# A convolution, attention and mixture-of-experts kernel on one core: first loads cut in two, the experts' first block spread over free buffers, table steps moved apart, one expert block less

## Chip, core and metric

One core of a Trainium2 chip. The metric is the device time of one execution in microseconds (us). The program's engines are TensorE (PE in the rows; PEld is its weight load), VectorE (DVE), ScalarE (ACT), GpSimd (POOL) and SyncE (SP, which here only issues DMAs).

## What is computed

```python
x = _L0_conv_ref(x, ...)              # x: 16 images, 128 channels, 32 x 32
t = _to_tokens(x)                     # 16 x 1024 tokens of 128
t = t + _L1_attn_ref(_ln_t(t))        # softmax(q q^T / sqrt(128)) q over the 1024 tokens of an image
t = t + _L1_ffn_ref(_ln_t(t), ...)
x = _from_tokens(t, x)
```

The convolution part is: a 1x1 convolution to 256 maps, a 5x5 Gaussian pooling of their exponentials and the logarithm of it, a shift of every map by a fraction of a pixel, a gate (sigmoid of a normalised second 1x1 convolution), a 1x1 convolution back to 128 channels, the input added, a batch norm and a relu. The last part sends each of the 16384 tokens to the two best of 8 experts (a router of 8 logits), and an expert is

```python
h = gelu(xe @ W1[e] + b1[e]);  y = h @ W2[e] + b2[e]      # 128 -> 512 -> 128
out = weight_1 * y_first + weight_2 * y_second
```

## The kernel before, in words

Each engine has its own program, written out by hand; engines meet at semaphores only (`wait_ge`, `then_inc`). In order of time:

**Conv stage.** `convs` runs 4 groups of 8 tiles (a tile is 4 rows of 4 images, 512 columns). ScalarE's `gather` casts a tile to a high part, POOL's `cols_left` subtracts it for the low part, TensorE's `conv` makes 6 matmuls for the gate (L1653) and 12 for the maps (L1661). ScalarE's `copy_gate` (L892) copies the gate tile to one of two buffers, and SP stores it to HBM (L614). A buffer is filled again only when its earlier store has landed (`gate_stored`). SP's queue holds all input loads and these stores in one line: weights, sigma, the first 4 images (2 MB), six small tensors, the next 4 images, then stores, and behind the second store of group 0 and of group 1 one more load of 2 MB (`load_x`).

**Operators, gate, batch norm.** They are not touched.

**Attention.** `images` runs steps b = -1 to 18, one image a step with neighbours overlapped; a step has eight parts j. TensorE computes `scores` and `context`. In step b image b-2 is routed: POOL scatters its rows to a table in HBM (L829), 16 indirect DMAs for an image.

**Experts.** A block is 256 rows of one expert. There are 136 blocks (`FFN_BLOCKS`): 128 full ones and 8 for what is left over of each expert. In the steps b = 16, 17 and 18 of `images` the blocks 0 to 23 are woven in, one with each j (`woven`); `blocks` runs the rest. For block i:

- SP loads 256 rows (L687), four buffers ahead (`RING`);
- TensorE's `ffn(i)` does the up matmuls of block i-1 (12, L1896), the transposes of block i (2, L1905), the down matmuls of block i-2 (16, L1914);
- ScalarE's `gelus` casts the transposed rows (L1032) and applies gelu for block i-1 (L1040);
- VectorE's `experts` splits the weights in two (L1577 to L1581), splits the rows (L1588) and adds the bias to the result of block i-2 (L1595), into one of four buffers `y_rows`;
- POOL's `give` stores that result with two indirect DMAs (L863). VectorE's L1595 waits for the store of four blocks earlier (`y_stored`).

In steps 17 and 18 POOL puts two scatters (L829) behind each block's stores: the rows of the last two images.

**The late table.** The first 32 blocks (`EARLY_SURE`) take their rows from the first 5 images; the table for the others is computed in `late_table` on VectorE with two helps of TensorE (`segments`, L1869 and L1874), in step b = 18, parts j = 0 to 5, which are blocks 16 to 21. Its second part is a scan: five small operations and seven dependent additions (L1527 to L1539).

```python
                if j == 2:                      # segments, TensorE
                    pe.wait_ge(seg_made, 1)
```

This wait stands ahead of the up matmuls of block 17.

**Merges.** As soon as an image's blocks are stored, its pairs are loaded, weighted, summed, transposed and written out (`merge_block` says behind which block).

## Time and profile before

| | us |
|---|---|
| median of 3 runs | 1481.15 (1477.82 to 1482.22) |
| the profiled execution | 1482.26 |
| its span in the trace | 1480.2 |
| TensorE busy | 1378.5 (93%) |
| VectorE busy | 1065.6 (72%) |
| POOL busy | 980.7 (66%) |
| ScalarE busy | 924.9 (62%) |

Times in the trace count from the start of the span. The table is an average over stages with different limits: what a change in one stage is worth has to be read from that stage's timeline, from who waits for whom. A row of a timeline is: start, duration, engine, line, operation, what is written and read, how many; in brackets the engine's idle time before it and what ended it.

### The profile page before, as it was taken

The page shows a single profiled execution, that of the slowest core. Times are in us where ns is not written, and L with a number is a line of the kernel's source. Part 1 is how long each engine was busy: PE and PEld are TensorE (multiplying, and loading weights), DVE is VectorE, ACT ScalarE, POOL GpSimd, SP SyncE. Part 2 cuts the span into 40 slices and gives each one's busy share as a digit, 9 for nine tenths or more (in the row PEclk, how much of TensorE's full clock was granted, in tenths as well). Part 3 has the DMA queues.
Part 4 walks back from the last instruction along what each step waited for, and adds up shares of the span by engine and source line. Part 5 has one row for each costly group of instructions (what it writes and reads, how often), then busy time and mean ns, then how long its engine had stood idle before and what let it go on. Part 6 is the DMA issues. An engine that isn't in the chain of part 4 may idle for free.

```text
span 1480.2 us, 35816 instructions
## 1 busy us (share of the span) xinstructions
PE 1378.5 (93%) x11400; PEld 1232.2 (83%) x11400; DVE 1065.6 (72%) x3438; ACT 924.9 (62%) x1823; POOL 980.7 (66%) x889
## 2 busy tenths in 40 slices
PE   5998999998896999999999998898999999999996
PEld 5897999997563777777777776788899999999995
DVE  6786777776575578788878838676566778776774
ACT  3565888785674666666666636454445677766664
POOL 4786888885442126777777746777777766576674
PEclk9998999999997999999999979999999999999998
DMA  7540000001862002111211100222332465544333
GB/s 282 214 185 29 0 0 0 0 0 70 315 199 74 1 2 72 61 43 64 88 39 43 39 24 32 69 81 81 94 116 81 135 203 164 174 127 154 123 112 110
DMA packets 77460, 136.82 MB, mean 92 GB/s; under 512 B 13781, under 2 KB 54237, under 8 KB 77185
## 3 DMA queue, kind: packets, MB, share of 16 engines
q1 hardware_dynamic: 57680, 91.94, 19.0%
q0 software_dynamic: 16896, 34.64, 6.8%
q10 hardware_dynamic: 2736, 8.39, 1.4%
q8 instruction: 79, 1.29, 0.4%
q14 instruction: 69, 0.56, 0.1%
HBM read 72.91 MB, written 63.05 MB: 92 GB/s over the span
## 4 chain that ended last, share of the span: by engine, by line
PE 73%; DVE 15%; ACT 4%; issue 3%; DMA 2%; POOL 2%; DVEq 0%; ACTq 0%; SPq 0%; POOLq 0%
PE ps L1914 15%; PE ps L1896 13%; PE ps L1674 8%; PE ps L1781 7%; PE ps L1759 6%; PE ps L1683 4%; PE ps L1731 4%; PE ps L1690 4%; PE ps L1653 3%; PE ps L1661 2%; DVE maps L1316 2%; PE ps L1905 2%; PE ps L1723 2%; DVE maps L1303 2%; DVE maps L1337 1%
## 5 line engine op out<-in xcount | busy, mean ns | idle before, releaser
L863 POOL DMA_INDIRECT expert_out<-maps x272 | 312.8, 1150 | 138.9 <-issue 90.9
L829 POOL DMA_INDIRECT routed<-maps x256 | 263.5, 1029 | 137.5 <-issue 77.1
L1914 PE MATMUL ps<-x_sb,maps 128*128 x2176 | 265.7, 275 | 3.5 <-ACT maps L1040 2.5
L1914 PEld LDWEIGHTS ps<-x_sb,maps 128*128 128x128 f32 x2176 | 253.8, 192 | 4.3 <-issue 4.3
L1896 PE MATMUL ps<-in_parts,w_parts 128*128 128x256 f32 x1632 | 231.4, 292 | 9.9 <-DVE in_parts L1588 9.4
L1896 PEld LDWEIGHTS ps<-in_parts,w_parts 128*128 128x128 f32 x1632 | 206.3, 193 | 11.8 <-DVE in_parts L1588 11.0
L1040 ACT ACTIVATE maps<-ps,maps 128x256 f32<-128x256 f32 x544 | 213.9, 483 | 0.0
L1759 PE MATMUL ps<-maps 128*128 128x512 f16 x768 | 190.1, 385 | 1.7 <-DVE maps L1311 1.4
L1032 ACT CAST in_parts<-ps 128x256 fp32r<-128x256 f32 x136 | 50.6, 372 | 191.4 <-PE ps L1905 191.3
L978 ACT ACTIVATE maps<-ps,small 128x1024 f32<-128x1024 f32 x96 | 106.6, 1111 | 86.6 <-PE ps L1759 86.6
L1674 PE MATMUL ps<-x_sb 128*128 128x128 f32 x1024 | 137.8, 279 | 3.9 <-DVE x_sb L1192 3.9
L1674 PEld LDWEIGHTS ps<-x_sb 128*128 128x128 f32 x1024 | 126.6, 195 | 5.0 <-DVE x_sb L1192 4.8
L1781 PEld LDWEIGHTS ps<-maps 128*128 128x128 f32 x1024 | 123.9, 194 | 6.6 <-ACT maps L978 1.3
L1759 PEld LDWEIGHTS ps<-maps 128*128 128x128 f16 x768 | 73.5, 99 | 66.2 <-issue 3.9
L1781 PE MATMUL ps<-maps 128*128 128x128 f32 x1024 | 126.9, 278 | 1.3 <-DVE maps L1337 1.3
L1595 DVE TENSOR_TENSOR maps<-ps,maps 128x256 f32<-128x256 f32 x136 | 57.6, 423 | 79.0 <-PE ps L1914 71.6
L1781 PEld LDWEIGHTS ps<-work,maps 128*128 128x128 f16 x1536 | 90.2, 98 | 27.9 <-issue 15.7
L1781 PE MATMUL ps<-work,maps 128*128 128x128 f16 x1536 | 96.1, 219 | 12.6 <-DVE maps L1316 11.3
L1577 DVE CAST w_parts<-x_sb 128x512 fp32r x136 | 60.2, 443 | 49.7 <-issue 44.0
L1581 DVE TENSOR_TENSOR w_parts<-x_sb,w_parts 128x512 fp32r<-128x512 f32 x136 | 93.5, 687 | 0.0
L1192 DVE TENSOR_TENSOR x_sb<-ps,chan_rows 128x512 f32<-128x512 f32 x64 | 44.3, 691 | 57.1 <-PE ps L1683 57.0
L767 POOL TENSOR_TENSOR x_sb<-dist,chan_rows 128x512 f32<-128x512 f32 x64 | 68.2, 1065 | 25.1 <-PE ps L1674 25.1
(232 smaller groups left out, 2832.6 us busy)
## 6 DMA issues: line engine op xcount, KB each, us to landing
x_sb<-routed SPq DMA_DIRECT2D x136, 136.0 KB, 2.2
maps<-expert_out SPq DMA_DIRECT2D x15, 1024.0 KB, 6.1
maps<-gate_conv SPq DMA_DIRECT2D x27, 512.0 KB, 3.5
x_sb<-in_x SPq DMA_DIRECT2D x6, 2048.0 KB, 10.2
gate_conv<-maps SPq DMA_DIRECT2D x16, 512.0 KB, 2.8
gate_conv<-x_sb SPq DMA_DIRECT2D x16, 512.0 KB, 2.6
out<-x_sb ACTq DMA_DIRECT2D x15, 512.0 KB, 5.7
expert_out<-maps POOLq DMA_INDIRECT x272
```

What stands on the lines that cost most here:

```text
L767: nc.gpsimd.tensor_tensor(quad(op_x[:, s]), over(dist), spread(off_x, i), ALU.subtract).then_inc(shift_x, 1)
L829: nc.gpsimd.indirect_dma_start(out=routed, out_offset=bass.IndirectOffsetOnAxis(ap=place_u[:, 1 - s, i:i + 1], axis=0), in_=route_rows[:, ...
L863: nc.gpsimd.indirect_dma_start(out=expert_out, out_offset=bass.IndirectOffsetOnAxis(ap=y_to[:, to, a:a + 1], axis=0), in_=y_rows[:, slot, ...
L978: nc.scalar.activation(e_row(j), ps[:, 2 * (j % 2):2 * (j % 2) + 2, :].rearrange("p a n -> p (a n)"), ACT.Exp, bias=small[:, 13:14], scale ...
L1040: nc.scalar.activation(hid[:, s, m, :], up_bank(s, m), ACT.Gelu, bias=biases[:, (r - 1) % RING, m:m + 1]).then_inc(gelu_done, 1)
L1577: nc.vector.tensor_copy(w1_parts[:, s, 0, :], weights[:, 0:HIDDEN]).then_inc(w1_high, 1)
L1581: nc.vector.tensor_tensor(w1_parts[:, s, 1, :], weights[:, 0:HIDDEN], w1_parts[:, s, 0, :], ALU.subtract).then_inc(w1_taken, 1)
L1674: ins = nc.tensor.matmul(ps[:, bank, cols], data[:, cols], operator[:, cols], start=True, stop=True)
L1759: ins = nc.tensor.matmul(ps[:, 2 * (j % 2) + k, :], left[:, s, j * P:(j + 1) * P], right[:, s, k * BANK:(k + 1) * BANK], start=right is le ...
L1781: ins = nc.tensor.matmul(ps[:, 4 + k, t * P:(t + 1) * P], left[:, n * P:(n + 1) * P], right, start=j == t == 0, stop=j == BLOCKS - 1 and t ...
L1896: ins = nc.tensor.matmul(up_bank(s, m), w1_parts[:, s, left, m * P:(m + 1) * P], in_parts[:, s, right, :], start=left == right, stop=left ...
L1914: ins = nc.tensor.matmul(ps[:, 1, (s * SUB + a) * P:(s * SUB + a + 1) * P], hid[:, s, m, a * P:(a + 1) * P], w2[:, ds(e, 1), m * P:(m + 1) ...
```

## The change

1. SP loads rows 0 to 7 of the first four images first (0.5 MB, semaphore `x_loaded[0]`), then weights and sigma, then the rest (1.5 MB, `x_reloaded[0]`). ScalarE's casts of the weights and VectorE's splits of them come before the work on sigma; the two exponentials of it come behind ScalarE's first gather. Tiles 2 to 7 of group 0 wait for the rest.
2. `FFN_BLOCKS` is 135. Eight experts' remainders of a total that is a whole number of blocks need at most 7 blocks more.
3. The two `in_parts` buffers and the two `w1_parts` buffers change places in memory. TensorE transposes block 0 ahead of the last two contexts (`turn_rows`), ScalarE casts it and VectorE does the whole `experts(0)` after the last but two context steps instead of after the last, and VectorE does it ahead of `tail_rows`.
4. The parts of `late_table` lie at blocks 17, 18, 20, 22, 24, 26, ahead of the addition of the results on VectorE, and behind the down matmuls on TensorE.

```diff
-FFN_BLOCKS = ALL_FULL + EXPERTS
+FFN_BLOCKS = ALL_FULL + EXPERTS - 1
...
-            for name, size, at in (("w1_parts", HIDDEN, 0), ("in_parts", TOK, HIDDEN)))
+            for name, size, at in (("in_parts", TOK, 0), ("w1_parts", HIDDEN, TOK)))
...
+        TABLE_PARTS = (17, 18, 20, 22, 24, 26)
...
+            def load_first_rows(y0, y1, done):
+                part = x_sb[:, 0:PER * TOKENS].rearrange("p (b n) -> p b n", n=TOKENS)
+                sp.dma_start(part[:, :, y0 * SIDE:y1 * SIDE],
+                             d["x"][0:PER].rearrange("b c n -> c b n")[:, :, y0 * SIDE:y1 * SIDE]).then_inc(done, 16)
+
+            load_first_rows(0, 8, x_loaded[0])
             sp.dma_start(w_att[:, :], d["w_att"]).then_inc(wts_loaded, 16)
             sp.dma_start(w_pre[:, :], d["w_pre"]).then_inc(wts_loaded, 16)
             sp.dma_start(sigma[:, :], d["sigma"]).then_inc(wts_loaded, 16)
-            load_x(0, 0, PER, x_loaded[0])
+            load_first_rows(8, SIDE, x_reloaded[0])
...
-                    sp.wait_ge(y_stored[r], 16 * SUB * blocks // RING)
+                    sp.wait_ge(y_stored[r], 16 * SUB * len(range(r, blocks, RING)))
...
-            act.wait_ge(norm_exp, 1)
-            nc.scalar.activation(tmp_row[:, :], sigma[:, :], ACT.Exp).then_inc(norm_exp, 1)
-            nc.scalar.activation(norm[:, :], sigma[:, :], ACT.Exp, scale=4.0).then_inc(norm_exp, 1)
...
             act.wait_ge(dist_made, 1)
+            act.wait_ge(wts_loaded, 16 * N_WTS)
...
+                if g == 0 and isinstance(t, int) and t == 0:
+                    norm_exps()
...
             def gelus(i, r, runs):
-                if isinstance(i, int) and i == 0:
-                    act.wait_ge(ctx_step, IMAGES * BLOCKS)
-                    nc.scalar.preload_act_table(ACT.Gelu)
+                if i == 0:
+                    act.wait_ge(ctx_step, IMAGES * BLOCKS - 2)
                 if runs(i):
...
+                if i == 0:
+                    act.wait_ge(ctx_step, IMAGES * BLOCKS)
+                    nc.scalar.preload_act_table(ACT.Gelu)
...
                 for j in range(BLOCKS):
+                    if j == 0 and b == IMAGES:
+                        experts(0, 0, lambda q: q >= 0)
                     if j == 0 and runs(b - 2):
                         tail_rows()
...
-                    woven(b, j, experts)
-                    if isinstance(b, int) and b == IMAGES + 2:
-                        late_table(j)
+                    if j > 0 or b != IMAGES:
+                        woven(b, j, experts)
...
                 merge(i)
+                late_table(i)
                 if runs(i - 2):
                     q, s, slot = i - 2, r % 2, (r - 2) % RING
...
                         elif j == 0:
+                            pe.wait_ge(exp_done, IMAGES * BLOCKS - 1)
+                            turn_rows(0, 0)
                             context(q, 1 - s, BLOCKS - 2)
                             context(q, 1 - s, BLOCKS - 1)
...
-                if j == 2:
+                if j == TABLE_PARTS[2]:
                     pe.wait_ge(seg_made, 1)
...
-                if runs(i):
...
+                if runs(i) and i != 0:
+                    turn_rows(i, r)
...
                     ins.then_inc(down_done, 1)
+                segments(i)
```

How instructions move, at three places. First ScalarE at the program's start (`w_in` holds both weights, `chan_rows` sigma and its exponentials, `x_parts` the gathered tile). Before:

```order
L876 ACTIVATE chan_rows<-chan_rows 128x256 [waits norm_exp]
L877 ACTIVATE chan_rows<-chan_rows 128x256
L883 CAST w_att_parts<-w_in 128x256 [waits dist_made]
L883 CAST w_pre_parts<-w_in 128x256
L900 CAST x_parts<-x_sb 128x512 [waits x_loaded0]
L900 CAST x_parts<-x_sb 128x512
```

After:

```order
L886 CAST w_att_parts<-w_in 128x256 [waits wts_loaded,dist_made]
L886 CAST w_pre_parts<-w_in 128x256
L911 CAST x_parts<-x_sb 128x512 [waits x_loaded0]
L890 ACTIVATE chan_rows<-chan_rows 128x256 [waits norm_exp]
L891 ACTIVATE chan_rows<-chan_rows 128x256
L911 CAST x_parts<-x_sb 128x512
```

The two exponentials went from the front to between the first two gathers.

Second, TensorE at the seam: the ranks of image 15 (bf16, `maps` 128x8), the contexts 6 and 7 of the last image (the first 128x128 x8, the second x24), the first experts. Before:

```order
L1797 MATMUL ps<-maps 128x8
L1781 MATMUL ps<-maps 128x128 x8
L1781 MATMUL ps<-work,maps 128x128 x24
L1905 MATMUL ps<-ident,x_sb 128x128 x2
L1896 MATMUL ps<-in_parts,w_parts 128x256 x12
```

After:

```order
L1816 MATMUL ps<-maps 128x8
L1902 MATMUL ps<-ident,x_sb 128x128 x2
L1800 MATMUL ps<-maps 128x128 x8
L1800 MATMUL ps<-work,maps 128x128 x24
L1924 MATMUL ps<-in_parts,w_parts 128x256 x12
```

The transposes of block 0 moved ahead of both contexts.

Third, VectorE around the scan of the late table (`w_parts` and `in_parts` are the split weights and rows of a block, `ps` in the one with 128x256 the result of a block). Before:

```order
L1588 TENSOR_TENSOR in_parts<-ps,in_parts 128x256
L1595 TENSOR_TENSOR maps<-ps,maps 128x256
L1527 COPY maps<-maps 128x8
L1528 TENSOR_TENSOR maps<-maps 128x96
L1530 SCALAR_TENSOR_TENSOR maps<-maps 128x104
L1532 TENSOR_TENSOR maps<-maps 128x96
L1535 TENSOR_SCALAR maps<-maps 128x1
L1539 TENSOR_TENSOR maps<-maps 128x104 x7
```

After:

```order
L1606 TENSOR_TENSOR in_parts<-ps,in_parts 128x256
L1543 COPY maps<-maps 128x8
L1544 TENSOR_TENSOR maps<-maps 128x96
L1546 SCALAR_TENSOR_TENSOR maps<-maps 128x104
L1548 TENSOR_TENSOR maps<-maps 128x96
L1551 TENSOR_SCALAR maps<-maps 128x1
L1555 TENSOR_TENSOR maps<-maps 128x104 x7
L1614 TENSOR_TENSOR maps<-ps,maps 128x256
```

The scan stands ahead of the addition of the results of block i-2 (L1595, now L1614), no longer behind it.

## Rows read from the trace of the kernel before

**Rows 1.** Windows (per engine busy us and count, granted clock, DMA share, GB/s); timeline, TensorE.

```profile
1082.00:1458.00 376.00, 376.00 (x3288) 376.00 (x3287) 272.10 (x769) 243.47 (x662) 255.36 (x215) 1.00 0.44 138
1090.82 1.67 PE L1896 MATMUL ps<-in_parts,w_parts 128*128 128x256 f32 x12
1094.25 1.68 PE L1896 MATMUL ps<-in_parts,w_parts 128*128 128x256 f32 x12
```

**Rows 2.** Timeline of the start.

```profile
7.14 0.39 ACT L883 CAST w_att_parts<-w_in 128x256 fp32r<-128x256 f32 x1
...
10.43 1.14 ACT L900 CAST x_parts<-x_sb 128x512 fp32r<-128x512 f32 x2 [2.59 <-DMA x_sb<-in_x]
...
12.54 2.90 PE L1653 MATMUL ps<-x_parts,w_att_parts 128*128 128x512 f32 x6 [12.54 <-POOL x_parts L734]
...
20.31 0.43 SPq L595 DMA_DIRECT2D x_sb<-in_x  x1
```

**Rows 3.** Timeline of the seam between attention and experts.

```profile
950.25 2.13 DVE L1303 TENSOR_SCALAR maps<-maps 128x128 f32<-128x128 f32 x8
...
953.50 0.41 DVE L1588 TENSOR_TENSOR in_parts<-ps,in_parts 128x256 fp32r<-128x256 f32 x1
...
953.97 2.93 PE L1896 MATMUL ps<-in_parts,w_parts 128*128 128x256 f32 x12 [4.03 <-DVE in_parts L1588]
...
957.77 0.42 DVE L1588 TENSOR_TENSOR in_parts<-ps,in_parts 128x256 fp32r<-128x256 f32 x1 [0.18 <-ACT in_parts L1032]
```

**Rows 4.** Timeline at the table steps.

```profile
1024.71 1.95 PE L1914 MATMUL ps<-x_sb,maps 128*128 x16
...
1028.59 2.07 DVE L1539 TENSOR_TENSOR maps<-maps 128x104 f32<-128x104 f32 x7
...
1030.72 0.71 PE L1869 MATMUL ps<-ident,maps 128*104 128x1 f32 x6 [4.06 <-DVE maps L1539]
1031.49 2.90 PE L1896 MATMUL ps<-in_parts,w_parts 128*128 128x256 f32 x12
...
1034.61 2.02 PE L1914 MATMUL ps<-x_sb,maps 128*128 x16
...
1042.28 1.67 PE L1896 MATMUL ps<-in_parts,w_parts 128*128 128x256 f32 x12 [0.46 <-issue]
```

**Rows 5.** Groups by line on POOL from 990 to 1074 us; then its timeline.

```profile
L863 POOL DMA_INDIRECT expert_out<-maps x32 | 32.4, 1012 | 10.2 <-issue 9.1 <-DVE maps L1595 1.1
L829 POOL DMA_INDIRECT routed<-maps x32 | 31.4, 982 | 9.8 <-issue 9.5 <-DVE maps L1595 0.3
...
988.98 0.98 POOL L863 DMA_INDIRECT expert_out<-maps  x1 [0.30 <-issue]
990.74 1.40 POOL L863 DMA_INDIRECT expert_out<-maps  x1 [0.79 <-DVE maps L1595]
...
1074.05 1.02 POOL L863 DMA_INDIRECT expert_out<-maps  x1 [0.30 <-issue]
```

**Rows 6.** Waits from 949 to 1100 us (total, times, longest); timeline; windows.

```profile
DVE maps L1595 <- DMA expert_out<-maps: 7.2, 3, 2.6
...
1078.47 2.05 PE L1914 MATMUL ps<-x_sb,maps 128*128 x16 [1.22 <-ACT maps L1040]
...
1066.00:1082.00 16.00, 13.27 (x108) 12.39 (x107) 7.38 (x22) 6.21 (x17) 12.04 (x14) 1.00 0.45 139
```

**Rows 7.** DMA issues by tensor (KB each, median us to landing); windows.

```profile
w_in<-in_w_att SPq DMA_DIRECT2D x1, 128.0 KB, 2.0
...
8.00:16.00 8.00, 3.46 (x10) 2.91 (x11) 4.74 (x8) 2.25 (x4) 2.60 (x2) 1.00 1.04 401
16.00:24.00 8.00, 8.00 (x49) 7.35 (x48) 5.26 (x9) 3.92 (x8) 4.67 (x4) 1.00 0.58 204
```

**Rows 8.** Timeline at the store of a gate tile.

```profile
31.28 1.07 ACT L892 COPY maps<-ps 128x512 f32<-128x512 f32 x2 [4.17 <-DMA gate_conv<-maps]
...
34.36 2.69 PE L1653 MATMUL ps<-x_parts,w_att_parts 128*128 128x512 f32 x6 [2.34 <-POOL x_parts L734]
```

More of the change, by code:

```diff
@@ L535, in program @@
         TABLE_STEP = IMAGES - 2
+        TABLE_PARTS = (17, 18, 20, 22, 24, 26)
+        assert TABLE_PARTS[0] >= 2 * TURN and TABLE_PARTS[5] < EARLY_SURE - 4
         assert TABLE_STEP >= EARLY + 2
@@ L896, in gather @@
                     act.wait_ge(x_loaded[g], 16)
+                elif g == 0 and not isinstance(t, int):
+                    act.wait_ge(x_reloaded[0], 16)
+                if isinstance(t, int) and t == 0:
                     if g == LATE:
@@ L1111, in _ @@
             dve.wait_ge(wts_loaded, 16 * N_WTS)
+            for k, (w, parts) in enumerate(((w_att, w_att_parts), (w_pre, w_pre_parts))):
+                dve.wait_ge(w_high, k + 1)
+                nc.vector.tensor_tensor(parts[:, 1, :], w[:, :], parts[:, 0, :], ALU.subtract).then_inc(w_split, 1)
             link(nc.vector.tensor_tensor(tmp_row[:, :], sigma[:, :], sigma[:, :], ALU.mult))
@@ L1564, in experts @@
             def experts(i, r, runs):
-                if isinstance(i, int) and i == 0:
+                if i == 1:
                     dve.wait_ge(ctx_step, IMAGES * BLOCKS)
+                if i == 0:
+                    dve.wait_ge(ctx_step, IMAGES * BLOCKS - 2)
                     dve.wait_ge(tables, 1)
@@ L1858, in attend @@
                         ranks()
-                    if isinstance(b, int) and b == IMAGES + 2:
-                        segments(j)
                     woven(b, j, ffn)
             def segments(j):
-                if j == 2:
+                if j == TABLE_PARTS[2]:
                     pe.wait_ge(seg_made, 1)
@@ L1870, in segments @@
                     ins.then_inc(seg_multiplied, 1)
-                if j == 4:
+                if j == TABLE_PARTS[4]:
                     pe.wait_ge(seg_made, 3)
@@ L1876, in segments, with turn_rows @@
                     ins.then_inc(seg_multiplied, 1)
+            def turn_rows(i, r):
+                slot = r % RING
+                pe.wait_ge(in_loaded[slot], (i - slot) * (16 // RING) + 16)
+                at_least(pe, in_ready, i)
+                for a in range(SUB):
+                    ins = nc.tensor.transpose(ps[:, 0, (r % 2 * SUB + a) * P:(r % 2 * SUB + a + 1) * P],
+                                              in_rows[:, slot, a, 0:P], ident[:, :])
+                ins.then_inc(in_turned, 1)
             def ffn(i, r, runs):
@@ L1899, in ffn @@
                             ins.then_inc(up_done, 1)
-                if runs(i):
-                    slot = r % RING
-                    pe.wait_ge(in_loaded[slot], (i - slot) * (16 // RING) + 16)
-                    at_least(pe, in_ready, i)
-                    for a in range(SUB):
-                        ins = nc.tensor.transpose(ps[:, 0, (r % 2 * SUB + a) * P:(r % 2 * SUB + a + 1) * P],
-                                                  in_rows[:, slot, a, 0:P], ident[:, :])
-                    ins.then_inc(in_turned, 1)
+                if runs(i) and i != 0:
+                    turn_rows(i, r)
                 if runs(i - 2):
```

19 lines of the change are left out of this document (10 added, 9 removed).

## The prediction

> **What bounds the kernel now.** I read the windows first, then the timeline of three places, then the waits. From 1082 to 1458 us TensorE is busy in every microsecond, at the full clock [rows 1]; two successive groups of twelve "up" matmuls (L1896) start 3.43 us apart there, so a block of experts costs 3.43 us. This stretch is bound by TensorE. Three other places are not: the start, where TensorE does nothing until 12.54 us [rows 2]; the seam from attention to experts, with a gap of 4.03 us before the first block's matmuls [rows 3]; and the stretch from there to 1082 us, where TensorE stands 4.06 us for one table step and has a second stop behind it [rows 4]. The question for each is not how long TensorE stands, but what would stop it next if it did not.
>
> For the experts' first stretch the reader must look at POOL, which is on no list of bottlenecks. While attention drains, each block brings it four indirect DMAs: two that store the block's results (L863) and two that scatter the last images' rows (L829). From 990 to 1074 us it issues 32 and 32 of them, with a fixed pause of 0.30 us each [rows 5]. From the first store at 990.74 to the store that begins at 1074.05, that is 83.3 us for 16 blocks, or 5.2 us a block against TensorE's 3.43. POOL falls behind, and has no pauses but those.
>
> The results sit in a ring of four buffers (RING), so VectorE's addition for a block (L1595) may write only when the block four before it is stored. At the end of POOL's backlog that is what stops everybody: three of these additions waited 7.2 us in all for "expert_out" [rows 6], and TensorE's "down" group behind the last of them started at 1078.47. In that window TensorE is busy 13.27 of 16 us. So the moment at which the full-speed stretch begins is set by POOL's chain, and not by the table steps before it.
>
> **One block less.** Twelve up, two transposes and sixteen down matmuls go, with their share of the other engines' work. All lie in the stretch where TensorE is always busy, and all merges move one block earlier with the end, so nothing is uncovered: **-3.4 us**. Bounds: 3.3 to 3.5.
>
> **The start.** Now the first loads are two weights, sigma and then 2 MB of input; ScalarE's first cast of input starts at 10.43 and TensorE at 12.54, 2.11 us later [rows 2]. Afterwards 0.5 MB of input goes first, then the 0.39 MB of weights and sigma. At 401 GB/s [rows 7], with the 2.0 us to landing that the first weights show [rows 7] and the first issue in the first microsecond, these 0.9 MB are in by about 5.1 us. Two weight casts (0.39 us each, overlapping [rows 2]) and the same 2.11 us follow: TensorE starts at about 7.9 us, 4.6 us earlier. The two exponentials now stand between ScalarE's first and second gather, behind VectorE's reciprocal; the second tile's data is ready by about 12 us, and TensorE, whose first six of 18 matmuls took 2.90 us at the start [rows 2], needs it at about 13. They are hidden.
>
> This 4.6 us doesn't all reach the end of the conv stage. ScalarE's copy at 31.28 us waited 4.17 us for the store of gate tile 2, and TensorE stood 2.34 us behind it [rows 8]. That store lies on SP's queue behind the third input load, issued at 20.31 us [rows 2], and the queue works in order. When conv starts earlier, stores and that load are issued earlier, but before 16 us the DMA engines are already full (share 1.04) with the first two groups' inputs, which the change does not shrink. What can be won is the time that they idled: from 16 to 24 us the share was 0.58 [rows 7], so 0.42 x 8 = 3.4 us. That is the upper bound. Below, nothing: if the early stores only queue, the copy stays at 31.28. I take **-3.0 us**, near the upper end, since the queue will be full without a break from 2 us on, and a few tenths are lost in the waits of the ring of two gate buffers, which will now be felt at tiles 2 and 3 too.
> The Trainium skill, "DMA: Bandwidth & Descriptors", section Bandwidth, speaks against the cut in two: it asks for transfers of at least 1 MiB for three quarters of the peak rate. If the 0.5 MB part ran at two thirds of the rate, it would cost 0.7 us more and the whole term would be -2.3. No row here shows a load of that size on an idle queue.
>
> **The seam.** The first block's transpose and ScalarE's cast move ahead of the last contexts, and VectorE's part for it ahead of the eight scalings at L1303. VectorE worked without a pause from there to the end of the part at 953.91 [rows 3], so its first block ends about 1.8 us earlier (before the scalings of 2.13 us), and TensorE's first up group starts near 952.2 instead of 953.97. The second block does not follow: VectorE's part for it ended at 958.19 after the same sum of work, with 0.18 us of waiting in it [rows 3]. TensorE gains 1.8 us once and gives most back; some 0.5 us stay.
>
> **The table steps.** The scan (5 small operations and 7 additions, the latter alone 2.07 us [rows 4]) was waited for by TensorE at once; afterwards TensorE reads it two blocks later, behind a down group, and the steps on VectorE come before the addition of the results instead of behind it. The first stop: the down group at 1034.61 should have come 3.43 after that at 1024.71, so 6.5 us were lost, with the low clock behind the idle time (an up group of 2.90 us for one of 1.68) in it. The second: the up group at 1042.28 should have come at 1034.61 + 1.7 + 3.43 = 1039.8, so 2.5 us more. Of these 9 us about 2.4 stay (the scan is still 3 us of VectorE in one block that has some 1.6 us to spare, and the few matmuls on TensorE remain). Locally, then, 6.5 us are freed.
>
> **What becomes of it.** POOL's chain does not shorten with either. It starts at a scatter behind the last image's ranks, which the change leaves in place, and up to 989.96 us it works without waiting. At 990.74 it waited 0.79 us for VectorE's addition instead of the usual 0.30 [rows 5], and took 1.40 us over it instead of 0.98. So at most 0.5 us, or 0.9 with the longer issue, can be pulled forward, if the seam brings this addition earlier. From then on it needs its 83 us. TensorE, no longer stopped at the table, catches up with it some five blocks into the fast blocks, and the additions at L1595 wait for stores from there on, seven or so instead of three. The down group that now starts at 1078.47 keeps its distance to the end of POOL's backlog. So seam and tables together: between 0 and -0.9, I take **-0.4 us**.
>
> **Sum:** -3.4 - 3.0 - 0.4 = -6.8 us. The profiled execution took 1482.26 us (span 1480.2); it becomes 1475.5, span 1473.4. It stood 1.1 us above the median of the three runs, 1481.15; against that median I forecast **1474.3 us**. What a measurement of this kernel can tell from no change is about 0.3%, 4.4 us.
>
> **Rivals.**
> *POOL does not hold it.* If the ring absorbed the backlog, or POOL's chain started earlier with the seam, the freed 6.5 us at the tables and 0.5 us at the seam would survive: -3.4 - 3.0 - 7.0 = -13.4, 1467.7 us. For it: in the stretch before 1066 no addition waited for a store. Against it: 5.2 us a block against 3.43, and 7.2 us of such waits already now. Chance 0.1.
> *The start's gain is lost in the queue.* If stores mixed into the input loads, or the small first part, keep the gate store of tile 2 at its time, only block and seam remain: -3.8, 1477.3 us. For it: the share of 1.04 until 16 us. Against: the 3.4 us of idle queue behind it. Chance 0.18.
> *The clock falls in the stretch paced by POOL: slower than before.* TensorE will there stand 1.4 to 1.7 us in each of about seven blocks. Behind idle times of 2.34 and 4.06 us it came back at the low level, an up group taking 2.90 for 1.68 us [rows 4, 8]. If these shorter pauses do the same, a block takes 1.7 to 2 times 3.43, that is 5.9 to 6.9 us; over 5.2 it is TensorE that paces, losing up to 1.7 us in each of seven blocks, 12 us, against 6.8 won: up to +5, 1486 us. It decides once five or more blocks run at the low level. Against it: three such pauses lie in the window from 1066 to 1082, whose granted clock is 1.00 [rows 6]. Chance 0.05.
> *The table steps stop TensorE all the same.* The scan is not cut, so a wait of some 1.7 us may show on VectorE's result around block 18. It changes nothing in the sum, being in front of POOL's limit.
>
> **How the numbers follow.** The forecast has 0.65: its own range is 1473.4 (3.4 + 3.4 + 0.9 won) to 1477 (start only 1.5, seam nothing), and the median of few runs moves by 1 to 2 us. With the lost start included, 1470.5 to 1479.5 holds 8 in 10; the 1467.7 and the slower case stay outside. Faster by over 0.3% is below 1476.7: nearly all of the forecast, the first rival and a third of the second, 0.77. Within 0.3%: 0.19. Slower: 0.04.
>
> **What would show it.** Right: the first matmul near 8 us; ScalarE's wait for a gate store near tile 4 longer than 4.17 us and ending near 28 us; no wait of TensorE on the scan; VectorE's additions waiting for "expert_out" much longer than 7.2 us in all, in about seven blocks; POOL without a pause between the same pairs of stores and scatters; and the distance from the last scatter (L829) to the next down group as before, with 3.43 us less behind it. Wrong: waits on "expert_out" of 7 us or less with a shorter stretch from the last context to the full-speed part, or a granted clock below 1.00 in that stretch.

## The result, and the profile after

The changed kernel takes 1474.84 us (median of 18 runs, 1471.96 to 1479.96), the kernel before 1481.18 in as many on the same chips. The ratio is 0.9957, 95% interval 0.9947 to 0.9967: 6.3 us less, where 6.8 were forecast (1474.3). The profiled executions differ by more, 1482.26 and 1472.49; why is a part of what follows, since the change doesn't account for the last 3.5 of these 9.8 us.

Lines of the code after have moved: the convolutions' matmuls are L1672 (were L1653), ScalarE's gate copy L900 (L892), "up" L1924 (L1896), "down" L1936 (L1914), VectorE's addition of results L1614 (L1595), its part for the input L1606 (L1588), the last image's places L1437 (L1422), the scan's readers L1888 and L1893 (L1869, L1874), POOL's stores L871 (L863) and scatters L837 (L829).

The start, timeline of the changed kernel (start, duration, engine, line, what; in brackets the idle time and what ended it), against [rows 2, 8]:

```profile
6.84 0.40 ACT L886 CAST w_att_parts<-w_in 128x256 fp32r<-128x256 f32 x1 [4.75 <-DMA chan_rows<-in_sigma]
...
9.71 2.90 PE L1672 MATMUL ps<-x_parts,w_att_parts 128*128 128x512 f32 x6 [9.71 <-POOL x_parts L742]
...
21.28 1.68 PE L1672 MATMUL ps<-x_parts,w_att_parts 128*128 128x512 f32 x6 [0.89 <-POOL x_parts L742]
...
27.84 1.07 ACT L900 COPY maps<-ps 128x512 f32<-128x512 f32 x2 [2.64 <-DMA gate_conv<-maps]
...
30.93 1.66 PE L1672 MATMUL ps<-x_parts,w_att_parts 128*128 128x512 f32 x6 [0.87 <-POOL x_parts L742]
...
56.02 1.66 PE L1672 MATMUL ps<-x_parts,w_att_parts 128*128 128x512 f32 x6 [2.17 <-POOL x_parts L742]
...
111.64 2.05 PE L1702 MATMUL ps<-x_sb 128*128 128x128 f32 x8 [4.38 <-ACT x_sb L938]
```

TensorE begins at 9.71, 2.83 us earlier and not 4.6. The copy that waits for the store of a gate tile comes at 27.84, 3.44 us earlier, which in this pair of profiles is just the 3.4 us that the prediction read as idle queue time. The copy waits less than before, not longer as foretold (2.64 for 4.17). Over five profiles of each start in this study it came at 30.03 to 31.28 before and at 27.55 to 28.78 after, 2.4 us apart by the means. The last row is where the operators behind the convolutions begin. The DMA issues of the first 30 us (KB each, median us to landing) and the two windows of [rows 7] say where the first of these times comes from:

```profile
x_sb<-in_x SPq DMA_DIRECT2D x1, 512.0 KB, 3.4
w_in<-in_w_att SPq DMA_DIRECT2D x1, 128.0 KB, 3.3
w_in<-in_w_pre SPq DMA_DIRECT2D x1, 128.0 KB, 3.5
chan_rows<-in_sigma SPq DMA_DIRECT2D x1, 128.0 KB, 4.5
...
8.00:16.00 8.00, 6.29 (x25) 5.48 (x26) 7.04 (x8) 3.35 (x8) 3.27 (x3) 1.00 1.04 405
16.00:24.00 8.00, 7.11 (x48) 6.18 (x47) 7.93 (x16) 4.04 (x8) 5.71 (x6) 1.00 0.96 334
```

The first input rows land 3.4 us after their issue, close to the 2.0 of a small load and 1.3 for 0.52 MB at 401 GB/s [rows 7]. But sigma needs 4.5, and both weight casts wait for it. From 16 to 24 us the DMA engines are now nearly full (0.96 for 0.58), as foreseen.

The seam and the experts' first stretch, against [rows 3, 4, 6] and two more rows of the kernel before, the places of the last image and the last of its scatters:

```profile
949.89 0.17 DVE L1422 CAST maps<-maps 128x16 uint32<-128x16 f32 x1
...
1072.79 0.96 POOL L829 DMA_INDIRECT routed<-maps  x1 [0.30 <-issue]
```

The changed kernel:

```profile
943.80 0.17 DVE L1437 CAST maps<-maps 128x16 uint32<-128x16 f32 x1
...
947.16 2.90 PE L1924 MATMUL ps<-in_parts,w_parts 128*128 128x256 f32 x12 [3.52 <-DVE in_parts L1606]
...
952.85 1.71 PE L1924 MATMUL ps<-in_parts,w_parts 128*128 128x256 f32 x12 [0.66 <-DVE in_parts L1606]
...
1027.10 2.05 PE L1936 MATMUL ps<-x_sb,maps 128*128 x16 [1.56 <-ACT maps L1055]
...
1046.36 2.05 PE L1936 MATMUL ps<-x_sb,maps 128*128 x16 [1.25 <-ACT maps L1055]
1051.46 2.05 PE L1936 MATMUL ps<-x_sb,maps 128*128 x16 [1.25 <-ACT maps L1055]
1056.58 2.05 PE L1936 MATMUL ps<-x_sb,maps 128*128 x16 [1.27 <-ACT maps L1055]
1062.31 2.05 PE L1936 MATMUL ps<-x_sb,maps 128*128 x16 [1.96 <-ACT maps L1055]
1067.49 2.05 PE L1936 MATMUL ps<-x_sb,maps 128*128 x16 [1.49 <-DVE maps L1614]
1071.87 2.05 PE L1936 MATMUL ps<-x_sb,maps 128*128 x16 [0.69 <-DVE maps L1614]
```

The stops of 4.06 us at the scan and of 2.5 behind it are gone, and six small ones, 4.4 to 5.7 us apart (the idle times in brackets), stand in their place, with one at 1027.10 ahead of them. Who causes them is in the waits of the whole span (total, times, longest), in POOL's rows, and in the windows:

```profile
DVE maps L1614 <- DMA expert_out<-maps: 16.7, 8, 2.8
...
L837 POOL DMA_INDIRECT routed<-maps x48 | 47.5, 990 | 17.6 <-issue 13.7 <-DVE maps L1437 3.2 <-DVE maps L1614 0.6
...
1066.18 0.96 POOL L837 DMA_INDIRECT routed<-maps  x1 [0.30 <-issue]
...
1014.00:1072.00 58.00, 48.53 (x410) 46.82 (x409) 33.02 (x102) 24.77 (x68) 44.29 (x46) 1.00 0.31 97
1072.00:1448.00 376.00, 376.00 (x3285) 375.87 (x3286) 272.06 (x770) 243.22 (x660) 256.57 (x217) 1.00 0.44 139
```

VectorE's additions wait 16.7 us in eight blocks for stores, where it was 7.2 in three [rows 6], and in two more profiles with the old seam and tables, start alone and one block less alone, it was 2.5 in one block and 4.3 in two. The group of scatters (L837) is that from 943 to 1068 us: 48 of them, with 13.7 us of the same fixed pause. The last one begins at 1066.18, and the last down group that waits starts 5.69 us behind it; before, these were 1072.79 and 1078.47, 5.68 apart. From the places of the last image (943.80) to that last scatter it is 122.38 us; before, from 949.89, it was 122.90. So POOL's chain set the start of the full-speed stretch in both kernels. In this pair it is 0.5 us shorter. That is no more than profiles of one seam differ: 122.65 to 122.90 us in three with the old one, and 122.38, 123.08 and 123.17 in the changed kernel, with the loads by image and with sigma apart. TensorE idles 9.5 of the 58 us ahead of it at a granted clock of 1.00; behind it, it is full again.

### The profile page after: what moved, and what is told of

The parts are those of the page before. It is cut to its first block, busy times and chain, and to the rows that moved or that the text cites. A ratio compares the mean times of both kernels' runs of the same rounds, so it can differ in the third digit from the quotient of the medians.

```text
span 1470.7 us, 35726 instructions
## 1 busy us (share of the span) xinstructions
PE 1371.1 (93%) x11370; PEld 1224.6 (83%) x11370; DVE 1064.1 (72%) x3432; ACT 923.7 (63%) x1818; POOL 979.3 (67%) x887
## 3 DMA queue, kind: packets, MB, share of 16 engines
q8 instruction: 78, 1.28, 0.4%
## 4 chain that ended last, share of the span: by engine, by line
PE 66%; DVE 13%; POOL 7%; issue 7%; ACT 4%; DMA 2%; POOLq 0%; DVEq 0%; SPq 0%; ACTq 0%
PE ps L1936 13%; PE ps L1924 10%; PE ps L1693 8%; PE ps L1800 7%; PE ps L1778 6%; PE ps L1702 4%; PE ps L1709 4%; PE ps L1750 3%; POOL routed L837 3%; POOL expert_out L871 3%; PE ps L1680 2%; PE ps L1672 2%; DVE maps L1331 2%; PE ps L1742 2%; PE ps L1902 2%
## 5 line engine op out<-in xcount | busy, mean ns | idle before, releaser
L871 POOL DMA_INDIRECT expert_out<-maps x270 | 310.3, 1149 | 137.9 <-issue 89.3
L837 POOL DMA_INDIRECT routed<-maps x256 | 263.8, 1031 | 137.4 <-issue 76.8
L1936 PE MATMUL ps<-x_sb,maps 128*128 x2160 | 264.0, 275 | 10.2 <-ACT maps L1055 7.3
L1936 PEld LDWEIGHTS ps<-x_sb,maps 128*128 128x128 f32 x2160 | 251.7, 192 | 12.0 <-issue 12.0
L1924 PE MATMUL ps<-in_parts,w_parts 128*128 128x256 f32 x1620 | 227.9, 290 | 9.6 <-DVE in_parts L1606 9.5
L1924 PEld LDWEIGHTS ps<-in_parts,w_parts 128*128 128x128 f32 x1620 | 203.0, 192 | 11.6 <-DVE in_parts L1606 7.7
L1614 DVE TENSOR_TENSOR maps<-ps,maps 128x256 f32<-128x256 f32 x135 | 57.0, 422 | 81.6 <-PE ps L1936 64.8
L1595 DVE CAST w_parts<-x_sb 128x512 fp32r x135 | 59.8, 443 | 49.4 <-issue 44.0
## 6 DMA issues: line engine op xcount, KB each, us to landing
x_sb<-in_x SPq DMA_DIRECT2D x5, 2048.0 KB, 10.3
```

Source lines behind the costliest of these rows:

```text
L837: nc.gpsimd.indirect_dma_start(out=routed, out_offset=bass.IndirectOffsetOnAxis(ap=place_u[:, 1 - s, i:i + 1], axis=0), in_=route_rows[:, ...
L871: nc.gpsimd.indirect_dma_start(out=expert_out, out_offset=bass.IndirectOffsetOnAxis(ap=y_to[:, to, a:a + 1], axis=0), in_=y_rows[:, slot, ...
L1595: nc.vector.tensor_copy(w1_parts[:, s, 0, :], weights[:, 0:HIDDEN]).then_inc(w1_high, 1)
L1924: ins = nc.tensor.matmul(up_bank(s, m), w1_parts[:, s, left, m * P:(m + 1) * P], in_parts[:, s, right, :], start=left == right, stop=left ...
L1936: ins = nc.tensor.matmul(ps[:, 1, (s * SUB + a) * P:(s * SUB + a + 1) * P], hid[:, s, m, a * P:(a + 1) * P], w2[:, ds(e, 1), m * P:(m + 1) ...
```

## The experiments

Each kernel ran in several rounds beside the kernel before. The ratio is to that kernel, whose median was 1482.3 us in the first four experiments, 1482.05 in the next four and 1481.5 in the last two.

**The start alone.** The kernel before with the new order of loads and the new first casts only:

```diff
+            load_first_rows(0, 8, x_loaded[0])
             sp.dma_start(w_att[:, :], d["w_att"]).then_inc(wts_loaded, 16)
...
-            load_x(0, 0, PER, x_loaded[0])
+            load_first_rows(8, SIDE, x_reloaded[0])
...
-            act.wait_ge(norm_exp, 1)
+            act.wait_ge(wts_loaded, 16 * N_WTS)
```

> Only the start is changed (first rows in a transfer of their own, weights split at once); 136 blocks, tables and seam as before. Theory A (queue): the whole worth is the time that the DMA queue idled between the first input loads and the gate store, at most 3.4 us, so -2.5 to -3.5 us in the median, 0.9977 to 0.9983 of before. Theory B (clock): the shorter stops of TensorE in the conv stage also spare it one or two stretches at the low clock; then -5 to -6.5 us, 0.9956 to 0.9966, and the granted clock stays 1.00 from 34 to 48 us, where it was 0.88. Theory C (the start's gain is lost in the queue): within 1 us of before.

Measured: 1479.03 us, ratio 0.9981 (0.9969 to 0.9993), 2.8 us less by the ratio and 3.3 by the medians. That is Theory A's value. B's sign in the trace came as well, a granted clock of 1.00 from 34 to 48 us; but two kernels with the old start, one block less alone and POOL relieved, show the same 1.00 there, so it isn't the new start's doing. The first matmul came at 9.78, the operators at 113.35.

**Seam and table steps alone.** The rest of the change without the dropped block:

```diff
-        w1_parts, in_parts = (
+        in_parts, w1_parts = (
...
+        TABLE_PARTS = (17, 18, 20, 22, 24, 26)
```

> Only seam and table steps are changed; start and 136 blocks as before. Theory A (POOL's chain paces the first experts): 0 to -0.9 us, ratio 0.9994 to 1.0000; VectorE's waits on expert_out rise from 7.2 us to 13 us or more. Rival (TensorE's stops at the table are on the path): -6.5 to -7 us, ratio 0.9953 to 0.9956, and the waits on expert_out stay near 7 us.

Measured: 1482.71 us, ratio 1.0005 (0.9991 to 1.002): nothing, as A had it. VectorE's waits for stores doubled all the same (the first row; the others are from the timeline):

```profile
DVE maps L1603 <- DMA expert_out<-maps: 15.1, 6, 2.7
...
958.96 2.93 PE L1913 MATMUL ps<-in_parts,w_parts 128*128 128x256 f32 x12 [2.75 <-DVE in_parts L1595]
...
990.99 1.02 POOL L865 DMA_INDIRECT expert_out<-maps  x1 [2.67 <-DVE maps L1603]
...
1082.11 2.05 PE L1925 MATMUL ps<-x_sb,maps 128*128 x16 [1.43 <-DVE maps L1603]
```

So the stops were removed and came back as waits, and this part of the change is worth nothing by itself. The profile shows one thing more. Here the second block's up group ran at the low level (2.93 us, where the changed kernel has 1.71), POOL had to wait three times for results (the longest 2.67 us), and the last down group that waits came 132.2 us behind the last image's places (949.90), where it is 128.1 to 129.0 in three profiles with the change and 128.3 to 128.6 in three with the old seam. The new seam did not shorten POOL's chain, but POOL can be held up, here by 3 to 4 us.

**One block less alone.**

```diff
-FFN_BLOCKS = ALL_FULL + EXPERTS
+FFN_BLOCKS = ALL_FULL + EXPERTS - 1
```

> The kernel before with 135 blocks, and neither the new start nor the new seam and table steps. Theory A (every full-speed block is one period of TensorE at the end): one period of 3.43 us less, 1477.8 where the kernel before takes 1481.2, ratio 0.9977, between 0.9965 and 0.9987. Rival B (the dropped block had been hidden beside the last merges and stores, or the tail now waits for them): under 1 us less, ratio above 0.9993. Rival C (the block removes more than its period, because the last merges also start earlier by their own wait): over 5 us less, ratio under 0.9966. In the trace, A has the full-speed stretch shorter by 3.4 us and the time from the last down matmul to the end as before.

Measured: 1477.51 us, ratio 0.9981 (0.9967 to 0.9995), 2.8 us less by the ratio and 4.5 by the medians; B and C both lie outside or at the very end of the interval. In the trace, the up group behind the second table step:

```profile
1039.31 2.21 PE L1896 MATMUL ps<-in_parts,w_parts 128*128 128x256 f32 x12 [0.46 <-issue]
```

To the end (span 1473.8) it is 434.49 us; in the kernel before, from 1042.28 [rows 4] to 1480.2, 437.92. The difference is 3.43, one period, but only by chance: it holds 1.0 us from the stretch that POOL paces. From the last down group that waits to the end it is 401.7 us before and 399.3 here, 2.4 less. One reason is in the tail behind the very last down group, before and then with one block less:

```profile
1461.43 2.05 PE L1914 MATMUL ps<-x_sb,maps 128*128 x16 [0.72 <-DVE maps L1595]
```

```profile
1454.41 2.05 PE L1914 MATMUL ps<-x_sb,maps 128*128 x16 [0.72 <-DVE maps L1595]
```

To the ends at 1480.2 and 1473.8 that is 18.8 and 19.4 us. The expectation had this time unchanged, and it is 0.6 us longer. The changed kernel has 19.3 too (1451.37 to 1470.7). POOL's last store starts 5.65 us behind the last down group instead of 4.91, and the last loads follow it. The number of blocks alone does not do it, as both kernels with spread scatters further down have 135 blocks and 18.7 us. Why stays open.

By the ratios the three parts alone make -2.8, +0.7 and -2.8, in all -4.9, each with an interval of about 2 us either way (by the medians -3.3, +0.4 and -4.5); together they made -6.3.

**POOL relieved.** The kernel before, and then the same with the new seam and table steps, both with 24 of the last two images' 32 scatters left out. This leaves out part of the computation: of those two images only the first 256 of 1024 tokens go to experts, and the rest of the blocks' rows are padding.

```diff
+        KEPT = 2
...
-                    if spread:
+                    if spread and j < KEPT:
                         scatter([j])
```

> The kernel before with less work on POOL: of the last two images only the first 256 of 1024 tokens are sent to the experts (24 of 32 scatters in the first expert blocks left out; the others' results are zeros stored early by SP; spare rows tripled). Number of blocks, TensorE's work and the table steps are the same. Theory A: without POOL's backlog the waits on expert_out (7.2 us) are gone and the start of the full-speed stretch comes 3.5 to 4 us earlier than in the kernel before; the stops at the table (6.5 and 2.5 us) stay: -3 to -4 us. Rival (POOL does not pace): no change, within 1 us.

> The same lightened POOL, with the new seam and table steps. To be compared with the run light_pool. Theory A: with POOL out of the way the freed time shows: 6 to 7.5 us less than light_pool, and 9.5 to 11 us less than the kernel before; no waits on expert_out. Rival (seam and tables are worth nothing even without POOL, because the scan just stops VectorE elsewhere): within 1.5 us of light_pool.

Measured: 1478.87 us, ratio 0.998 (0.9967 to 0.9992) for the first, 3.4 us less than the kernel before; 1472.13, ratio 0.994 (0.992 to 0.996) for the second. In the first one's profile the time from the last image's places to the end is 1.7 us shorter than before (528.6 for 530.3), less than the 3.5 to 4 that were expected there. With POOL relieved, seam and tables are worth 6.7 us by the medians, 5.9 by the ratios and 7.3 in the profiles from the last image's places to the end (528.6 and 521.3); with POOL as it is they were worth nothing. Neither twin has a wait of L1595's addition for a store. That is the strongest evidence here: the same edit, and only the lightened POOL, the same in both twins, between nothing and some 6 us. The 6.5 us of the prediction's sum for "locally freed" is the right size.

**Sigma on a semaphore of its own**, on the changed kernel:

```diff
-            sp.dma_start(sigma[:, :], d["sigma"]).then_inc(wts_loaded, 16)
+            sp.dma_start(sigma[:, :], d["sigma"]).then_inc(sigma_loaded, 16)
...
+            dve.wait_ge(sigma_loaded, 16)
             link(nc.vector.tensor_tensor(tmp_row[:, :], sigma[:, :], sigma[:, :], ALU.mult))
```

> The changed kernel, where the casts of the two weights wait for the two weights' transfers and no longer for sigma's too (sigma has a semaphore of its own, and VectorE alone waits for it). In the profile of the changed kernel the casts began at 6.84 us, when sigma had landed, and the weights were there at about 5.4. Theory A (the queue of gate stores and input loads sets the end of the convolutions, not the first matmul): first matmul near 8.3 us, 1.4 us earlier, and the whole 0 to 0.4 us less than the changed kernel, ratio to the kernel before 0.9954 to 0.9958. Rival B (the first matmul sets it): 1.4 us less at the end, ratio 0.9948. Under A TensorE's stop behind the gate store near 21 us grows by what the first matmul gains.

Measured: 1475.63 us, ratio 0.9961 (0.9948 to 0.9975). The timeline:

```profile
8.96 2.90 PE L1674 MATMUL ps<-x_parts,w_att_parts 128*128 128x512 f32 x6 [8.96 <-POOL x_parts L743]
...
111.46 2.05 PE L1704 MATMUL ps<-x_sb 128*128 128x128 f32 x8 [4.37 <-ACT x_sb L939]
```

Against the changed kernel's profile the first matmul comes 0.75 us earlier (1.4 were expected) and the operators 0.18. But that the edit did this is not shown: in the six profiles of the new start in which the casts do wait for sigma, the first matmul came at 8.75 to 9.78 us, for sigma landed 3.5 to 4.5 us after its issue. One of them, from the run with spread scatters further down:

```profile
8.78 2.90 PE L1686 MATMUL ps<-x_parts,w_att_parts 128*128 128x512 f32 x6 [8.78 <-POOL x_parts L742]
```

The expected interval for the ratio was too narrow for the measurement, which can't tell A from B. The profiles speak for A: with the first matmul at 9.71, 8.96, 8.75 and 8.78 us the operators began at 111.64, 111.46, 112.25 and 114.26, no earlier for the earlier ones. A's other sign, a longer stop near 21 us, did not come (0.88 for 0.89); 0.5 of the 0.75 us were lost before it, in a second group that ran at the low level for longer (2.72 for 2.24).

**Input loads by image**, on the changed kernel: the third and fourth load of 2 MB in four transfers each, one behind every second gate store. The diff shows the loads; the loop around SP's gate stores is written out for it, and the wait for a group's input counts four transfers.

```diff
-                if isinstance(t, int) and t == 1 and g + 2 < GROUPS:
-                    load_x(g + 2, (g + 2) * PER, (g + 3) * PER, x_loaded[g + 2])
+                if t % 2 == 1 and g + 2 < GROUPS:
+                    n = (g + 2) * PER + t // 2
+                    load_x(g + 2, n, n + 1, x_loaded[g + 2])
```

> The changed kernel, with the third and fourth load of inputs cut into four transfers of one image each, one behind every second gate store, in place of one transfer of four images behind the second. Theory A (TensorE's stops of 0.87 near 31 us and 2.17 near 56 us come from the gate stores queued behind a 2 MB load, and what TensorE then loses is also the low clock that can follow a stop): both stops go or shrink under 0.4 us, the operators begin 2 to 3 us earlier than at 111.64, and the whole takes 1.5 to 4 us less than the changed kernel, 1471 to 1473, ratio to the kernel before 0.993 to 0.9947. Rival B (the bytes themselves hold the DMA engines, wherever the load stands): the stops only move to other gate stores with the same sum, within 0.7 us of the changed kernel, ratio 0.9952 to 0.9962. Rival C (the loads' last image lands too late for its group): a new wait of the input's cast at the third group, slower than the changed kernel.

Measured: 1470.53 us, ratio 0.9922 (0.9906 to 0.9938), 5 us less than the changed kernel, a little more than A gave. TensorE has no stop left between the first matmul and the operators but for 0.9 us:

```profile
PE ps L1675 <- POOL x_parts L745: 9.9, 2, 9.0
...
34.00:48.00 14.00, 14.00 (x91) 12.60 (x90) 12.23 (x21) 8.63 (x16) 11.48 (x11) 1.00 0.76 266
48.00:62.00 14.00, 14.00 (x91) 12.62 (x90) 12.39 (x21) 8.72 (x15) 11.53 (x11) 1.00 0.80 295
...
107.55 2.04 PE L1705 MATMUL ps<-x_sb 128*128 128x128 f32 x8 [4.37 <-ACT x_sb L941]
```

The same bytes, in pieces that a gate store can pass between, cost TensorE next to nothing; the operators begin 4.09 us earlier than in the changed kernel's profile, 5.0 earlier than the mean of the new start's five. So it was the large loads ahead of small stores in SP's queue that held the start, and B is out.

**Late scatters spread over the blocks**, on the changed kernel, four for three blocks behind each block's own stores, and one more image routed before the first block:

```diff
-EARLY = 5
+EARLY = 6
...
-                    if spread:
-                        scatter([j])
...
+                late_scatters(i)
```

> The changed kernel, where the last two images' 64 scatters of routing rows are no longer woven into the first images' worth of blocks 32 at a time, but issued by GpSimd four per three blocks over 24 blocks behind the blocks' own stores, and one more image is routed before the first block (EARLY 6 in place of 5), so that the blocks have sure rows for longer. Theory A (GpSimd's backlog of issues paces the blocks at about 5.2 us in place of 3.43 and swallows what the seam and the table steps free): VectorE's waits on expert_out (16.7, 8, 2.8 us) mostly go, and the whole takes 3 to 7 us less than the changed kernel, 1468 to 1472, ratio to the kernel before 0.991 to 0.994. It is bounded by the run with most late scatters left out, which took 6.7 us less than its own twin without the new seam. Rival B (the number of issues is what counts, wherever they stand): the waits come back later, no gain, ratio 0.995 to 0.9965. Rival C (one more early image delays the first block by more than its blocks give back): slower than the changed kernel.

(The scatters moved are 32, 16 for each of the last two images; the 64 of that text is a slip.) Measured: 1472.67 us, ratio 0.9933 (0.991 to 0.9957), 3.5 less than the changed kernel by the ratios. And its control, with the sixth early image and the scatters where they were:

> A control for the spread scatters: the changed kernel with one more image routed before the first block (EARLY 6 in place of 5) and its scatters left woven as they are. Theory A (the gain of the spread scatters comes from where they stand): the waits on expert_out stay near 17 us and the time within 0.15% of the changed kernel, ratio 0.994 to 0.997. Rival B (the gain came from the larger number of early images, which moves work off the blocks' stretch): waits on expert_out well under 17 us and a ratio of 0.9925 to 0.9940.

Measured: 1479.87 us, ratio 0.9988 (0.9973 to 1.0002). Neither theory had that: with the sixth image alone the kernel is some 4.6 us slower (2 to 7 by the two intervals), so that with six early images the scatters' place is worth 8 us (4 to 12) and not 3.5 (0.9933 against 0.9988). The waits, one_more_early first, then the spread scatters:

```profile
DVE maps L1614 <- DMA expert_out<-maps: 15.4, 7, 2.8
```

```profile
DVE maps L1628 <- DMA expert_out<-maps: 10.6, 5, 3.3
```

The first is as A said; the 10.6 us are more than "mostly gone". In the windows from 1010 to 1440 us TensorE's busy time shows a part of it (control, then spread scatters):

```profile
1010.00:1440.00 430.00, 419.69 (x3642) 417.79 (x3641) 302.86 (x875) 264.06 (x713) 296.91 (x262) 1.00 0.42 132
```

```profile
1010.00:1440.00 430.00, 422.10 (x3678) 420.32 (x3677) 305.31 (x882) 265.97 (x720) 298.53 (x263) 1.00 0.43 136
```

TensorE idles 7.9 in place of 10.3 us. From the last image's places to the end the two profiles are 8.1 us apart (531.5 and 523.4), like the timed runs. The control's loss I can place, but not explain: its second block ran at the low clock, the window from 950 to 960 us having 0.53 where the changed kernel had 0.87,

```profile
950.00:960.00 10.00, 8.12 (x40) 7.72 (x39) 5.14 (x18) 4.42 (x12) 7.56 (x9) 0.53 0.27 79
```

and the stretch from the first up group to the last waited down group took 4.3 us more. The sixth image isn't needed for that: seam and tables alone, with five early images, showed the same low second block and the same loss. Whether the sixth makes it more frequent, one profile doesn't say. That stays open.

**Both improvements together.**

> Both earlier edits on the changed kernel: input loads by image (ratio 0.9922 alone) and late scatters spread over the blocks (0.9933 alone), where the changed kernel has 0.9957. Theory A (the two lie in different stages and neither gives back the other's gain): the gains add, 3.5 and 2.4 thousandths less than 0.9957, so 0.9898, about 1466.5 to 1468, within 0.988 to 0.9915. Rival B (what comes earlier at the experts is lost in GpSimd's remaining backlog, as with the seam): no less than the better of the two alone, 0.992 to 0.993. In the trace A shows no stop of TensorE in the convolutions and under 11 us of waits on expert_out.

Measured: 1465.36 us (1462.41 to 1468.34), ratio 0.9892 (0.9873 to 0.9912). The gains add, as A had it, and the result is 16 us below the kernel before and some 9.6 below the changed one. The operators begin at 107.10; the additions' waits of 13.6 us are more than A's bound of 11. This is the best version of the study.

## Why the prediction was right, and where it was not

**One block, -3.4.** The period is right, the rest of the step is not quite. "All merges move one block earlier with the end, so nothing is uncovered": but the tail behind the last down group is 0.6 us longer with 135 blocks than with 136 (19.3 and 19.4 for 18.8), and 3.43 less 0.6 is 2.8. The changed kernel has 2.9 us less behind its last waiting down group than the kernel before (398.8 for 401.7), below the bound of 3.3, and the timed runs of the block alone say 2.8 (0.7 to 4.9).

**The start, -3.0.** The size was right within the noise, 2.8 us (1.0 to 4.6) in the timed runs, and so was the mechanism; one step was wrong. "TensorE starts at about 7.9 us" was 1.8 us too early, and 0.9 to 1.9 in the other profiles: the step took 0.9 MB of transfers as one stream, all in by 5.1 us, but sigma landed at 6.8, 4.5 us after its issue, with the 1.5 MB part right behind it in the queue. The cap saved the term. The copy behind the gate store was to come near 28 us and came at 27.84, but its wait was to be longer than 4.17 us and was 2.64. That it moved by just the 3.4 us of idle queue time is the luck of one pair, as five profiles of each say 2.4. The mechanism is shown by the runs on either side: an earlier first matmul does not make the operators earlier, and a queue in smaller pieces gives 4.09.
The prediction set against this the Trainium skill's rule ("DMA: Bandwidth & Descriptors", section Bandwidth), which asks for at least 1 MiB for three quarters of the peak. The traces do not bear out the 0.7 us that it estimated for the 0.5 MB part: that took 3.4 us from issue to landing here and 3.4 to 3.8 in all seven profiles of the new start, 0.1 to 0.5 over what the full rate gives. A somewhat later first matmul would hardly have mattered either, by the four starts listed at sigma's run.

**Seam and tables, -0.4.** Right in mechanism, shown by POOL's relief. A gain of 0.4 us is not shown: the pair of profiles has 0.5 (122.90 to 122.38 us), two other profiles of the new seam have 0.2 to 0.5 us more than the old, and the timed run has +0.7 (-1.3 to +3.0). "POOL's chain does not shorten" held, but nothing in the prediction had it grow, as it did by 3 to 4 us where the second block fell to the low clock. Two steps inside were off as well. The first up group was to start 1.8 us earlier; against the last image's places it came 0.72 earlier (3.36 us behind it, not 4.08), and the second block 0.26 later (9.05 for 8.79), so the seam gave nothing that lasted. And the waited blocks are eight and not seven, a count that differs by profile (six to eight).

**The rivals.** "POOL does not hold it" (1467.7) is what happened once POOL was relieved, and not otherwise. "The start's gain is lost in the queue" is out by the start alone. In the changed kernel the clock did not fall in the stretch that POOL paces: 1.00 over 58 us with stops of up to 1.96. It was not as safe as that sounds: the clock fell in the second block, ahead of that stretch, in three other profiles with the new seam. The scan's wait of 1.7 us came nearly as told: one down group waits 1.56 at 1027.10, with no effect.

**Why one pair of profiles shows 9.8 us.** By the profile, the operators began at 118.11 us before and 111.64 after, 6.47 earlier. That isn't all the change's. The old start was profiled five times in this study, in kernels that are the same up to there: 118.11, 117.07, 114.33, 113.92 and 113.51. The new start too: 111.64, 113.35, 112.25, 111.46 (with sigma apart) and 114.26. The means are 115.4 and 112.6, 2.8 apart, like the timed runs' 2.8, with an error of about 1 us. So the profile of the kernel before had a slow start and that of the changed one a quick one, 3.7 us between them. The row of the kernel before:

```profile
118.11 2.04 PE L1683 MATMUL ps<-x_sb 128*128 128x128 f32 x8 [4.38 <-ACT x_sb L925]
```

The spread within a start has two sources. One is when the gate stores land: the group behind the stop near 31 to 34 us starts within a range of 1.2 us in either version. The other is what TensorE's clock does behind a stop of about 2 us. Two kernels with the same old start, seam and tables alone first, then POOL relieved:

```profile
33.36 2.92 PE L1661 MATMUL ps<-x_parts,w_att_parts 128*128 128x512 f32 x6 [2.01 <-POOL x_parts L736]
59.92 2.33 PE L1661 MATMUL ps<-x_parts,w_att_parts 128*128 128x512 f32 x6 [2.07 <-POOL x_parts L736]
```

```profile
33.32 1.66 PE L1662 MATMUL ps<-x_parts,w_att_parts 128*128 128x512 f32 x6 [2.19 <-POOL x_parts L738]
58.25 1.68 PE L1662 MATMUL ps<-x_parts,w_att_parts 128*128 128x512 f32 x6 [2.02 <-POOL x_parts L738]
```

The same matmuls behind the same stops take 2.92 us or 1.66. From the group behind the last stop, near 56 to 61 us, to the operators it is 57.2 us where the clock fell there and 55.6 or 55.7 where it did not. Of each start, three profiles kept the full clock behind both of these stops; by these the starts are 2.1 us apart (113.9 and 111.8), which is nearer to what the queue alone gives. With the new start the earlier of the two stops is mostly shorter (0.86 to 1.69 us in four of five profiles, 2.38 in one, for 2.01 to 2.34), so it may also spare chances of a low clock. The prediction took no account of it.

The sum was nearly met (6.3 for 6.8), with each of the two large terms a little smaller than told; the timed runs can't resolve such differences.

## What to carry to other kernels

When a stop of a busy engine is removed, look for a second engine whose own chain ends at the same moment: POOL's row of indirect DMAs, 1.28 us each with their pause, swallowed some 6 us of freed time, and spreading them over more blocks was worth more than the steps on VectorE. Distrust a single pair of profiles most where it fits: 3.43 and 3.44 us came out here just as forecast, and both by chance. On a queue that works in order, a large load ahead of a small store that someone waits for holds them all up (here by stops of 0.9 to 2.4 us); the same bytes in pieces between the stores cost next to nothing. Judge an effect of a few us from several profiles of the same stage, not from one pair, where stops of some 2 us lie in it.

## What was not expected of the hardware

- Behind idle times of 2.0 to 2.2 us TensorE came back sometimes at its low level and sometimes at the full one, with the same program up to there: 2.92 or 1.66 us for six matmuls of 128x512. The operators' start moved by up to 4.6 us within one version of the start. Among the blocks it is the same: in the changed kernel a down group behind 1.96 us took the usual 2.05; with the loads by image one behind 2.17 took 3.57; in the control with the sixth image an up group behind 1.88 took 2.93; with both improvements a down group behind 2.34 took 2.05.
- With the new seam, the first block's up group stood behind the same 3.5 us of idle time in every profile. Where it came back at the low level (2.90 us, four profiles) the second block's ran at the full one, behind 0.66 to 1.49 us. Where it came back at the full level (1.66 to 1.68 us, three profiles) the second block's idle time grew to 1.88 to 2.75 us and its up group took 2.93. In two of these three the full-speed stretch began 3 to 4 us later. (In an eighth profile the first took 2.11 us, in between.)
- Small loads issued right ahead of large ones landed late: 128 KB took 2.0 us with nothing before it [rows 7], 3.3 right behind a 512 KB load, and 4.5 as the last of three such, with 1.5 MB issued 0.47 us after it. The last differs from one profile to the next, 3.5 to 4.5 us in seven.
- Executions of the changed kernel lie between 1471.96 and 1479.96 us, 8 us apart, which is more than each part of this change is worth.
